# Attention by slots: 32-row score products and a mask-and-extreme operation per head

## What was changed

The attention is written by slots numbered 0 to 82. Graph t has its scores in slot 12 + t; work of a whole group has a fixed offset in slots. Slots 0 to 11 stand among the steps of the last LSTM pair (8 slots did before). The scores are four products a graph, one a head, each of 32 rows of q_t and k_t, into four banks of PSUM; k is stored plainly by one activation a group, and the zeroing of k_exp by GpSimd is gone. VectorE's mask addition (all heads in one operation) and row maximum (another) become one tensor_tensor_reduce a head: it adds the mask and takes the row minimum of the negated scores. The copy of v into v_aug and that of x1_t into x1t_hi pass from VectorE to ScalarE. v, k and q share one PSUM bank in turn, and the weighed values have one bank where they had two, as have the scores of a head. Statistics of both layernorms are taken in smaller pieces, and the second normalization is done in two halves two slots apart. Loops of the slots are plain in both kernels.

```diff
-    MASKED = -3e38
+    MASKED = 3e38
...
-        resid = part(early, 2, 1)[:, 0]
-        x1_t = part(early, 3, 1)[:, 0]
-        x1 = part(early, 4, 3)
-        q_t = part(early, 7, 3)
-        v_aug = early[:, 10 * BANK:16 * BANK].rearrange("p (r b h w) -> p r b h w", r=3, b=GB, h=HEADS)
-        k_exp = early[:, 16 * BANK:28 * BANK].rearrange("p (r h c) -> p r h c", r=3, h=HEADS)
+        resid = part(early, 2, 2)
+        x1_t = part(early, 4, 1)[:, 0]
+        x1 = part(early, 5, 4)
+        q_t = part(early, 9, 2)
+        k_t = part(early, 11, 2)
+        v_aug = early[:, 13 * BANK:19 * BANK].rearrange("p (r b h w) -> p r b h w", r=3, b=GB, h=HEADS)
...
-        neg_max = sb("neg_max", [128, 2, HEADS])
+        rstd = sb("rstd", [128, 2, 2, GB])
+        shift = sb("shift", [128, 2, 2, GB])
+        least = sb("least", [128, 2, HEADS])
...
+        HEAD = 12
+        SLOTS = HEAD + B + 7
...
-        TRANSPOSES, K_AND_V, Q, SCORES, PROB_T, WEIGHED = 0, 1, 2, 3, 5, 6
+        TRANSPOSES, KQV, PROB_T, WEIGHED, SCORES = 0, 1, 2, 3, 4
...
+        def graph_at(n, later):
+            t = n - HEAD - later
+            return [t] if 0 <= t < B else []
+        def group_at(n, offset):
+            g, beside = divmod(n - offset, GB)
+            return [g] if beside == 0 and 0 <= g < NG else []
...
-        SLOTS_AFTER = {0: [0], 2: [1], 3: [2, 3], 5: [4], 6: [5, 6, 7]}
-        PE_SLOTS_AFTER = {**SLOTS_AFTER, 6: [5, 6], 7: [7]}
-        POOL_SLOTS_AFTER = {0: [0], 2: [1], 3: [2, 3, 4], 5: [5], 6: [6, 7, 8]}
+        SLOTS_AFTER = {0: [0, 1, 2], 2: [3], 3: [4, 5, 6], 4: [7], 5: [8], 6: [9, 10], 7: [11]}
+        PE_SLOTS_AFTER = {0: [0, 1, 2], 2: [3], 3: [4, 5, 6], 4: [7], 5: [8], 6: [9], 7: [10, 11]}
...
-                if s.p == SKIPS and pair.number == 0:
-                    share = 18 * BANK // (2 * SKIPS)
-                    at = 10 * BANK + (2 * s.k + s.stream) * share
-                    nc.gpsimd.memset(early[:, at:at + share], 0.0).then_inc(ones_made, 1)
-                    if s.last and s.stream == 1:
-                        pool.wait_ge(ones_made, 2 * SKIPS)
-                        nc.gpsimd.memset(v_aug[:, :, :, :, HD:HD + 1], 1.0).then_inc(ones_made, 1)
+                if s.p == SKIPS and pair.number == 0 and s.last and s.stream == 1:
+                    nc.gpsimd.memset(v_aug[:, :, :, :, HD:HD + 1], 1.0).then_inc(ones_made, 1)
...
+                for g in group_at(n, 22):
+                    pool.wait_ge(shift_made[1], seen(g + 1))
+                    pool.wait_ge(stored[g % 3], seen(16 * (g // 3)))
+                    alone(pool)
+                    if g == NG - 1:
+                        normalize(1, g, out_tile[:, g % 3], y[:, g % 3], range(3, GB)).then_inc(out_made, 1)
+                    else:
+                        normalize(1, g, out_tile[:, g % 3], y[:, g % 3], range(2))
+                for g in group_at(n, 24):
+                    if g < NG - 1:
+                        normalize(1, g, out_tile[:, g % 3], y[:, g % 3], range(2, GB)).then_inc(out_made, 1)
...
-            def attention_slot(g, b):
-                if slot_exists(g, b, 1):
-                    m = (b - 1) % 2
-                    act.wait_ge(max_made, seen(g.times(GB, b)))
-                    act.wait_ge(probt_made, seen(g.times(GB, b - 2)))
+            def attention_slot(n):
+                for t in graph_at(n, 1):
+                    m = t % 2
+                    act.wait_ge(max_made, seen(t + 1))
+                    act.wait_ge(probt_made, seen(t - 1))
                     for h in range(HEADS):
                         last = nc.scalar.activation(by_head(prob[:, m])[:, h], by_head(masked[:, m])[:, h],
-                                                    ACT.Exp, bias=neg_max[:, m, h:h + 1])
+                                                    ACT.Exp, bias=least[:, m, h:h + 1],
+                                                    scale=-1.0)
                     last.then_inc(prob_made, 1)
-                if slot_exists(g, b, 2):
-                    m = b % 2
-                    act.wait_ge(probt_made, seen(g.times(GB, b - 1)))
-                    act.wait_ge(weighed_made, seen(g.times(GB, b - 3)))
-                    nc.scalar.activation(prob_t[:, m], bank[:, PROB_T], ACT.Copy).then_inc(probt_out, 1)
-                if b == 0 and exists(g, -1):
-                    act.wait_ge(x1t_made, seen(g.times(1, 2)))
-                    act.wait_ge(v_made, seen(g.times(1, 1)))
-                    act.wait_ge(x1t_lo_made, seen(g.times(1, 1)))
+                for t in graph_at(n, 2):
+                    act.wait_ge(probt_made, seen(t + 1))
+                    act.wait_ge(weighed_made, seen(t - 1))
+                    nc.scalar.activation(prob_t[:, t % 2], bank[:, PROB_T], ACT.Copy).then_inc(probt_out, 1)
+                for g in group_at(n, 8):
+                    act.wait_ge(x1t_made, seen(g + 1))
+                    act.wait_ge(q_made, seen(g))
+                    act.wait_ge(v_made, seen(g))
+                    act.wait_ge(x1t_lo_made, seen(g))
+                    nc.scalar.activation(x1t_hi[:], bank[:, TRANSPOSES], ACT.Copy)
                     nc.scalar.activation(x1_t, bank[:, TRANSPOSES], ACT.Copy).then_inc(x1t_out, 1)
-                if b == 2 and exists(g, -1):
-                    nxt = g.ring(3, 1)
-                    act.wait_ge(k_made, seen(g.times(1, 2)))
-                    if g.number >= 2:
-                        act.wait_ge(scores_made, seen(g.times(GB, -4)))
-                    act.wait_ge(ones_made, 2 * SKIPS + 1)
-                    for h in range(HEADS):
-                        rows = of(h, HD)
-                        last = nc.scalar.activation(k_exp[rows, nxt, h], bank[rows, K_AND_V], ACT.Copy)
-                    last.then_inc(k_spread, 1)
-                    act.wait_ge(q_made, seen(g.times(1, 2)))
-                    nc.scalar.activation(q_t[:, nxt], bank[:, Q], ACT.Copy, scale=HD ** -0.5).then_inc(q_out, 1)
+                for g in group_at(n, 9):
+                    act.wait_ge(v_made, seen(g + 1))
+                    act.wait_ge(ones_made, 1)
+                    if g >= 3:
+                        act.wait_ge(weighed_made, seen((g - 2) * GB))
+                    nc.scalar.activation(v_aug[:, g % 3, :, :, 0:HD].rearrange("p b h w -> p (b h) w"),
+                                         bank[:, KQV].rearrange("p (n w) -> p n w", w=HD), ACT.Copy).then_inc(v_out, 1)
+                for g in group_at(n, 10):
+                    act.wait_ge(k_made, seen(g + 1))
+                    if g >= 2:
+                        act.wait_ge(scores_made, seen((g - 1) * GB))
+                    nc.scalar.activation(k_t[:, g % 2], bank[:, KQV], ACT.Copy).then_inc(k_out, 1)
+                for g in group_at(n, 11):
+                    act.wait_ge(q_made, seen(g + 1))
+                    nc.scalar.activation(q_t[:, g % 2], bank[:, KQV], ACT.Copy, scale=-HD ** -0.5).then_inc(q_out, 1)
...
+            def moments_of(norm, g, b):
+                dve.wait_ge(bn_made[norm], seen(g * GB + b + 1))
+                last = nc.vector.bn_aggr(moments[:, norm, g % 2, b], stats[:, norm, g % 2, b])
+                if b == GB - 1:
+                    last.then_inc(mom_made[norm], 1)
...
-                if slot_exists(g, b, 0):
-                    m = b % 2
-                    dve.wait_ge(scores_made, seen(g.times(GB, b + 1)))
-                    dve.wait_ge(prob_made, seen(g.times(GB, b - 1)))
-                    nc.vector.tensor_tensor(by_head(masked[:, m]), by_head(bank[:, SCORES + m]),
-                                            rows_of(mask[:], HEADS), ALU.add).then_inc(masked_made, 1)
-                    dve.wait_ge(masked_made, seen(g.times(GB, b + 1)))
-                    nc.vector.tensor_reduce(neg_max[:, m], by_head(masked[:, m]), AX_X, ALU.max,
-                                            negate=True).then_inc(max_made, 1)
...
+                for t in graph_at(n, 0):
+                    dve.wait_ge(scores_made, seen(t + 1))
+                    dve.wait_ge(prob_made, seen(t - 1))
+                    for h in range(HEADS):
+                        last = nc.vector.tensor_tensor_reduce(by_head(masked[:, t % 2])[:, h], bank[:, SCORES + h, 0:T], mask[:],
+                                                              1.0, 3.4e38, ALU.add, ALU.min, least[:, t % 2, h:h + 1])
+                    last.then_inc(max_made, 1)
...
-                    dve.wait_ge(x1t_out, seen(g.times(1, 2)))
-                    dve.wait_ge(q_made, seen(g.times(1, 1)))
-                    nc.vector.tensor_copy(x1t_hi[:], x1_t).then_inc(x1t_hi_made, 1)
...
-                    nc.vector.tensor_copy(v_aug[:, g.ring(3), :, :, 0:HD].rearrange("p b h w -> p (b h) w"),
-                                          bank[:, K_AND_V].rearrange("p (n w) -> p n w", w=HD)).then_inc(v_out, 1)
...
-                if slot_exists(g, b, 0):
-                    m, now = b % 2, g.ring(3)
```

(187 more changed lines are left out.)

120 lines of the change are left out of this document (36 added, 84 removed).

## The computation

```python
h = relu(adj @ (x @ Wg0 + bg0)); h = relu(adj @ (h @ Wg1 + bg1))     # per graph
for p in 1..4:                                                       # LSTM over windows of p nodes,
    h[:, last node of each window] = lstm(windows of p nodes)        # its last state put back
x1 = layernorm(x + h)
q, k, v = split(x1 @ W)                                              # 4 heads of 32
scores = q @ k.T / sqrt(32) + where(adj == 0, -inf, 0)               # per graph and head, 128x128
out = layernorm(x1 + softmax(scores) @ v)
```

## Baseline

| | before |
|---|---|
| time, median of 3 runs | 548.43 us (547.35 to 549.65) |
| profiled execution, its own time | 549.36 us |
| its span in the trace | 547.6 us |
| TensorE matmuls busy | 510.6 us (93%) |
| VectorE busy | 416.3 us (76%) |
| ScalarE busy | 380.0 us (69%) |
| GpSimd busy | 298.4 us (54%) |
| mean granted TensorE clock | 0.987 |

### Its profile

One profiled execution on the slowest core, in us unless ns is written; L12 is line 12 of the kernel. 1 busy time (PEld: TensorE's weight loads), 2 busy tenths in 40 slices (PEclk: granted clock), 3 DMA queues, 4 the chain that ended last, 5 costly groups with the idle time before them and its releaser, 6 DMA issues. The chain is left out here.

```text
span 547.6 us, 9304 instructions
## 1 busy us (share of the span) xinstructions
PE 510.6 (93%) x2884; PEld 415.6 (76%) x2884; DVE 416.3 (76%) x949; ACT 380.0 (69%) x796; POOL 298.4 (54%) x395
## 2 busy tenths in 40 slices
PE   5999999799999899999999987999999999999994
PEld 4888888587778888988777765677777777777773
DVE  1487788768787777777758687588888888888885
ACT  2678778667676576667557446778788888888783
POOL 1256657633323333224536367368788888877755
PEclk9999999999999999999999998899999999999998
DMA  5521110000000000000000000001111112111001
GB/s 155 154 59 39 43 36 0 21 1 1 0 1 1 1 1 1 2 0 1 0 2 0 21 0 19 20 21 40 40 40 38 41 40 64 53 40 41 19 21 57
DMA packets 29951, 15.54 MB, mean 28 GB/s; under 512 B 944, under 2 KB 29904, under 8 KB 29904
## 3 DMA queue, kind: packets, MB, share of 16 engines
q1 hardware_dynamic: 29408, 14.62, 9.2%
q10 hardware_dynamic: 496, 0.34, 0.3%
HBM read 10.76 MB, written 4.19 MB: 27 GB/s over the span
## 5 line engine op out<-in xcount | busy, mean ns | idle before, releaser
L589 ACT ACTIVATE late<-bank,gate_bias 128x512 f32<-128x512 f32 (+1 forms) x252 | 145.1, 640 | 32.2 <-PE bank L948 27.6
L474 POOL TENSOR_TENSOR seq_lo<-late,seq_hi 128x512 fp32r<-128x512 f32 (+1 forms) x36 | 44.5, 1236 | 99.2 <-DVE seq_hi L745 99.2
L894 PE MATMUL bank<-seq_lo,wih_hi 128*128 128x512 f32 (+1 forms) x252 | 93.4, 371 | 4.0 <-POOL seq_lo L500 4.0
L648 ACT ACTIVATE late<-late,neg_max 128x128 f32<-128x128 f32 x256 | 81.8, 394 | 20.1 <-DVE neg_max L832 20.1
L889 PE MATMUL bank<-seq_hi,wih_hi 128*128 128x512 f32 (+1 forms) x252 | 95.0, 377 | 0.0
L890 PE MATMUL bank<-seq_hi,wih_lo 128*128 128x512 f32 (+1 forms) x252 | 93.3, 370 | 0.0
L595 ACT ACTIVATE late<-late 128x512 f32<-128x512 f32 (+1 forms) x72 | 42.0, 584 | 65.2 <-DVE late L731 38.4
L474 POOL TENSOR_TENSOR state_lo<-late,state_hi 128x512 fp32r<-128x512 f32 (+1 forms) x36 | 44.3, 1229 | 68.9 <-DVE state_hi L745 68.8
L740 DVE SCALAR_TENSOR_TENSOR late<-late 128x512 f32<-128x512 f32 (+1 forms) x72 | 52.8, 734 | 32.1 <-ACT late L595 24.8
L727 DVE SCALAR_TENSOR_TENSOR late<-late 128x512 f32<-128x512 f32 (+1 forms) x72 | 61.0, 847 | 16.3 <-ACT late L589 15.7
L1012 PE MATMUL bank<-early 128*128 128x512 f32 x128 | 67.3, 608 | 0.0
(11 more groups left out here) (94 smaller groups left out, 1022.2 us busy)
## 6 DMA issues: line engine op xcount, KB each, us to landing
early<-in_x SPq DMA_DIRECT2D x32, 256.0 KB, 2.8
out_x<-late SPq DMA_DIRECT2D x16, 256.0 KB, 2.2
early<-in_L_gnn_Wih SPq DMA_DIRECT2D x1, 768.0 KB, 5.9
early<-in_L_gnn_Whh SPq DMA_DIRECT2D x1, 768.0 KB, 7.5
early<-in_L_gnn_Wih SPq DMA_DIRECT2D x1, 256.0 KB, 3.0
wqkv<-in_L_gnn_W ACTq DMA_DIRECT2D x1, 192.0 KB, 4.7
w<-in_L_gnn_Wg ACTq DMA_DIRECT2D x1, 64.0 KB, 2.1
adj_nat<-in_adj SPq DMA_DIRECT2D x1, 64.0 KB, 1.9
```

Source lines behind the costliest of these rows:

```text
L474: nc.gpsimd.tensor_tensor(lo, shaped(state[:, s.stream], s.p), hi.bitcast(F32), ALU.subtract).then_inc(state_lo_made, 1)
L589: nc.scalar.activation(gates[:, s.stream, gate, 0:COLS[s.p]], bank[:, gates_at(s, pair) + gate, 0:COLS[s.p]], ACT.Tanh, bias=gate_bias[:, ...
L648: last = nc.scalar.activation(by_head(prob[:, m])[:, h], by_head(masked[:, m])[:, h], ACT.Exp, bias=neg_max[:, m, h:h + 1])
L894: return nc.tensor.matmul(dst, hi, x_lo, start=False, stop=stop)
```

## On the chip

Run time went down by 3.5%.

The kernel after took 529.05 us (median of 4 runs, 527.99 to 532.14), the kernel before 548.73 us beside it: a ratio of 0.9653, 95% interval 0.9607 to 0.9698. The profiled execution took 527.99 us, with a span of 526.3 us. In one of the runs further down, the one with all score products in the same rows, one of the four executions was in a slower state (575.2 us); it is left out of that run's time and ratio.

A forecast was written before the change was run, and what follows sets the result against it. TensorE was taken to bound the attention group of 12.55 us; with all engines near 10.5 to 11, a group of 11.4 us saves 1.15 us over about 14 groups, 16 us: 532 us, range 518 to 548.

The forecast's parts named there:

- TensorE bounds a group: Attention: TensorE busy 19.31 us of 20, so 12.1 us of the 12.55 us a group of four graphs takes.
- About 0.55 us a graph: Score products on TensorE: side by side in different rows, estimated 0.55 us a graph, saving 1.2 us, leaving 10.9.
- without overlap nothing is saved: Score products on TensorE: four heads of 128 columns are the same number of columns, 0.86 us a graph.
- all four engines end up near 10.5 to 11: Attention group: TensorE 10.9, ScalarE about 10.3, VectorE 9.5 to 10.8, GpSimd 10.8 us; single banks let none run ahead.
- 9.5 to 10.8 us a group forecast: VectorE in the attention: loses addition, maximum and two copies (1.1 us), gains four fused operations; near 9.5 to 10.8 us.
- Four fused operations were priced at 1.2 to 1.6 us a graph: VectorE's mask and minimum: about 1.2 to 1.6 us a graph with the minimum's write, from 0.292 us per 128x128 operation.
- ScalarE's three extra evictions against four lost ones: ScalarE in the attention: loses 2.3 us of spreading k, gains three evictions of about 0.6 us: about 10.3 us a group.
- I take 11.4 us a group: Attention group time after the change: 11.4 us, 1.15 us less than before.
- Over about 14 groups: Attention: the saving of 1.15 us a group counted over about 14 groups, 16 us in all.
- LSTM and tail stay: Stretches before and after the attention: no change in time expected.
- The other side: Attention: no overlap, fused operations 0.45 us each, VectorE needs 12 us; 12.9 us a group, kernel 553 us; slower 0.14.

## Looking back

### Why the prediction was right

The main cause of the gain is that the score products of the four heads, each in its own 32 rows of the array and with its own bank, run side by side, and that TensorE's work was what set the time of a group. The scores of a graph hold TensorE 0.43 us after, and 0.86 to 0.91 us before. A group of four graphs went from 12.55 us to 11.14 us. With the same kernel and all four products put in the same rows it took 13.20 us, and the kernel 566.7 us, where the kernel after takes 529.1 us and the kernel before 548.7 us. Most of the gain needs a second part of the change as well: k is now evicted by one activation. With the four activations put back beside the new products the kernel took 543.3 us, 5 us less than before, a group 11.73 us, and ScalarE was busy 19.5 of 20 us. These runs, by what each keeps ("new slots" are the attention as rewritten, with its single banks, the fused operation and the copies moved to ScalarE):

| score products | k evicted | group us | kernel us |
|---|---|---|---|
| kernel before, one of 128 rows | in four | 12.55 | 548.7 |
| new slots, one of 128 rows | in four | 12.86 | 560.4 |
| new slots, four in the same rows | in one | 13.20 | 566.7 |
| new slots, four in own rows | in four | 11.73 | 543.3 |
| kernel after: new slots, four in own rows | in one | 11.14 | 529.1 |

Read by its rows, the table parts the outcome: the new slots without the rest cost 12 us, the new products in their own rows and banks give back 17 us, and the single activation for k another 14 us. No run has the new products in the old slots, so whether the new slots were needed for the gain is open.

Point by point:

- That TensorE bounds a group, both before and after, was right. Only changes to its products or waits, or a load that filled ScalarE, moved the group. The chain of waits of the page after goes mostly through GpSimd (22%, beside 13% of issue), which is busy 17.8 of 20 us; but when VectorE's wait for GpSimd was moved out of TensorE's way, the group fell by only 0.41 us, to 10.73 us, with TensorE busy 19.87 of 20 us.
- "About 0.55 us a graph" for overlapped scores was an estimate. They take 0.43 us up to the next instruction, where one product of 128 rows in the same slots took 0.91 us. The products ahead of them grew from 0.84 us to 0.94 us, and the transposes behind them from 0.44 us to 0.49 us. In all that saves 0.33 us a graph, 1.3 us a group (1.2 predicted). So the size came out because misses offset each other: the overlap is better than the estimate and the old product dearer than the 0.86 us it was put at, but the neighbours pay 0.15 us that the prediction didn't have. The Trainium skill, page "TensorE: Matmul & The Clock Gate", section "Measured speedup vs the span model", has a speedup of 3.07 for four row tiles of 32 rows and 512 columns; here, at 128 columns, it is 2.5 (1.08 us in the same rows, 0.43 us in different ones).
- That "without overlap nothing is saved" was too mild. In the same rows the four products took 1.08 us, more than the one product with zeros.
- That "all four engines end up near 10.5 to 11" us a group held for TensorE alone. The loads of about 10.8 us a group had been read from one stretch of 20 us, which isn't a whole number of groups. Over eleven whole groups, first before, then after:

```profile
380.00:518.05 138.05, 134.26 (x860) 104.39 (x859) 119.97 (x408) 113.02 (x287) 109.65 (x197) 1.00 0.14 41
```

```profile
380.00:502.54 122.54, 119.34 (x1124) 104.21 (x1123) 87.11 (x649) 108.00 (x277) 108.70 (x199) 1.00 0.15 45
```

A group has 12.2 us of TensorE before and 10.8 after, 10.9 and 7.9 of VectorE, 10.3 and 9.8 of ScalarE, 10.0 and 9.9 of GpSimd.
- VectorE missed most, with 9.5 to 10.8 us a group forecast (its own terms add up to 9.0 to 10.6). Four fused operations were priced at 1.2 to 1.6 us a graph, from single durations; they start 0.21 us apart, so a graph has 0.85 us of them, and the whole comes to 7.9 us. It cost nothing, since VectorE wasn't the limit: with the fused operation undone in the kernel after it took 527.8 us (TensorE could then overwrite the scores a little sooner), and with it alone in the kernel before 547.6 us, a ratio of 0.9991 (0.9977 to 1.0004). The fused operation, half of what the change is named for, is worth nothing in time.
- ScalarE's three extra evictions against four lost ones left 9.8 us a group, with 10.3 forecast from a start that was 0.5 us too high: the difference was priced well. That this matters was said only by half; with the four activations put back beside the new products, the load rose to 11.4 us a group and 14 of the 20 us of the gain were lost.
- "I take 11.4 us a group": it was 11.14 us. "Over about 14 groups" was too few: the scores run over 15.75. The two sizes account for 22 us where 16 were predicted. "LSTM and tail stay" missed by 3.5 us: the first score comes 2.8 us later, and the tail is 0.7 us longer. In the profiled executions the 22.2 us of the groups, 2.6 us more in the groups at the start and the end, and the 3.5 us lost make 21.3 us; between the medians it is 19.7 us, and 529.05 us for 532 predicted. That the two lie so near is in part luck, as the gain of the groups was put 6 us too low and the loss at both ends left out.
- The other side, products that don't overlap and VectorE at 12 us, named the right condition in its first half: without overlap the kernel took 566.7 us, slower than before. VectorE was never near, and 0.45 us for each fused operation would have made 11.4 us a group, not 12.

### What to carry to other kernels

Where a contraction has 32 rows, spreading one operand with zeros to fill the array cost its columns in full and extra evictions besides; products in separate rows and banks took 0.43 us where the padded one took 0.86 to 0.91 us. In the same rows, with banks of their own, they were slower than the padded one, 1.08 us; whether they need the separate banks wasn't tried. A gain on the bounding engine is only had down to the next one: sum all engines by stage first, over whole rounds of the loop, and remove the work that would become the limit in the same change. Fusing operations on an engine that isn't the limit brought nothing here, although ScalarE waited for VectorE's maximum some 14 us in all between 365 and 520 us.

### What the runs showed of the hardware

- Eight records of 32 rows and 128 columns take 1.08 us in the same rows, 0.135 us each, where two records of 128 rows and 512 columns did four heads in 0.91 us in the same slots: short products in the same rows cost 19% more than one with the same columns. Why isn't shown.
- Standing next to products of 32 rows has a price of its own. Eight records of 128x64 take 0.94 us up to a 32-row product (428.32 to 429.26) and 0.84 us up to one of 128 rows (439.35 to 440.19 with one product of 128 rows in the new slots). Four transposes take 0.49 us behind 32-row products (429.69 to 430.18) and 0.44 us behind one of 128 rows (438.01 to 438.45 there). The Trainium skill, page "TensorEngine Tiling (Array Packing)", section "Key Properties", says that a change of the tiling mode drains TensorE; the 0.10 us and 0.05 us agree with that, though no trace shows the draining itself.
- The fused operation leaves two records, one of 284 ns and a read of the accumulator of 82 ns, and yet the next one starts 0.21 us after the one before. The two records are as the page "VectorE: DVE Perf Modes" of the Trainium skill, section "Two Vector instructions with no wait between them", describes an operation that writes out its accumulator.
- The start of the attention lost clock in the kernel before and in every kernel with the new slots. After, TensorE stood idle for 3.00 us and then 3.54 us between 334 and 342 us, and from 340 to 350 us the granted clock was 0.56 on average, so mostly the lower level of 1.2 GHz. Before, TensorE stood idle for 2.05 us up to 338 us and 1.08 us up to 341.7 us, and the clock was 0.50 from 340 to 346 us and 0.69 on average from 340 to 350 us. What this stretch costs apart from the waits wasn't tried.
